# A two-layer vision block on eight cores: layer 1's TensorE filters as exact small-tile products, and 14 tail taps moved to TensorE

### What does this kernel compute?

```python
def _L1_conv_ref(x, ...):
    xn = layernorm over channels of x
    qkv = dwconv(einsum('bchw,oc->bohw', xn, w_qkv), w_dw, None, 1)     # 3x3, each channel by itself
    q, k, v = jnp.split(qkv, 3, axis=1)
    attn = relu(einsum('bhcn,bhdn->bhcd', qn, kn) * temperature)        # qn, kn: normed rows
    LP = relu(four quarters of v's channels, pooled to 1, 3, 5, 7 squared and resized back)
    HP = jnp.concatenate([dwconv(v_img[:, :72], conv3_w, conv3_b, 1),   # 3x3
                          dwconv(v_img[:, 72:144], conv5_w, conv5_b, 2),# 5x5
                          dwconv(v_img[:, 144:], conv7_w, conv7_b, 3)]) # 7x7
    crpe = qn * HP + LP
    out = Ch ** (-0.5) * einsum('bhcd,bhdn->bhcn', attn, v) + crpe
    return einsum('bchw,oc->bohw', out, w_proj)
x = x + _L0_conv_ref(_gn(x), ...)
x = x + _L1_conv_ref(_gn(x), ...)
```

### What was edited?

The split into upper and lower parts goes, for the value image, for the weights of layer 1's filters and for the attention product of the outputs. In its place stands one padded float32 image `vv`, with `vvs`, a copy by DMA of its lower half with the partitions swapped. The inner taps become 64x64 tiles, four side by side (two taps ahead of the gram loop, one each in its blocks 0, 2 and 4), and the edge taps become 128x64 products, two side by side, all ahead of the gram loop; half of the edge sums go to a bank of their own and reach the HP sum through ScalarE (`eb`) and VectorE. Of the tail's 49 taps 14 go to TensorE (`tail_taps`, on `vtp` and a moved copy `vts`, four 64x64 tiles of 256 pixels side by side), VectorE keeps 22 and GpSimd 13; GpSimd adds its products onto the TensorE sum. All filter diagonals are built by GpSimd in layer 0. The pooled image LP is no longer added by VectorE to the main tile's sum: it goes into the outputs as a product of its own. The diff, cut to its core:

```diff
-V_TAPS = 26
+V_TAPS, N_G = 22, 13
 NV_INNER = 4
 V_LAST1 = (V_TAPS - 2) // 2 * 2 + 1
-G_TAPS = list(range(V_TAPS, 49))
+G_TAPS = list(range(V_TAPS, V_TAPS + N_G))
+T_TAPS = list(range(V_TAPS + N_G, 49))
...
-EDGES_LATE = 8
+INNER_FIRST = 2
+GRAM_INNER = (0, 2, 4)
...
+            sy.dma_start(vts[C1:C0, :, :], vtp[0:C1, QR:SR, :]).then_inc(vts_ready, 16)
+            sy.dma_start(vts[0:C1, :, :], vtp[C1:C0, 0:QR + 6, :]).then_inc(vts_ready, 16)
...
+            sy.dma_start(vvs[0:C1, :, :], vv[C1:C0, HR:VP, :]).then_inc(vvs_ready, 16)
+            sy.dma_start(vvs[C1:C0, :, :], vv[0:C1, HR:VP, :]).then_inc(vvs_ready, 16)
+            flat = vv[C1:C0, :, :].rearrange("p row col -> p (row col)")
+            for at, size, moved in ((0, EDGE_A, 4 * VP), (EDGE_A, EDGE_B, 4)):
+                sy.dma_start(edge[0:C1, at:at + size], flat[:, moved:moved + size]).then_inc(edges_copied, 16)
+                sy.dma_start(edge[C1:C0, at:at + size], flat[:, 0:size]).then_inc(edges_copied, 16)
...
+            diagonals(dt, vec[:, V_HP1 + T_TAPS[0]:V_HP1 + 49], s_diag)
+            diagonals(dn[:, 0], vec[:, V_HP0:V_HP0 + len(P_INNER)], s_diag)
+            diagonals(dn[:, 1], swapped[:, 9:], s_diag)
+            diagonals(de, vec[:, V_HPE:V_HPE + 8], s_diag)
...
-            diagonals(dh, V_HP0, len(P_INNER), s_dh)
-            diagonals(de, V_HPE, 8, s_de, ident2[:, :])
...
-            for n in range(1, len(G_TAPS)):
+            for n in range(len(G_TAPS)):
                 gp.wait_ge(products_ready, n + 1)
-                if n > 1:
-                    gp.wait_ge(products_added, n - 1)
-                gp.tensor_tensor(acc, products[0] if n == 1 else acc, products[n % RING], ALU.add).then_inc(products_added, 1)
+                if n == 0:
+                    for i in range(2):
+                        ps.wait_taken(gp, ("tt", i))
+                else:
+                    gp.wait_ge(products_added, n)
+                gp.tensor_tensor(acc, acc, products[n % RING], ALU.add).then_inc(products_added, 1)
...
-            def conv_taps(outs, diag, taps, src, parts, start, stop):
-
-                last = None
-                for k, (dy, dx) in enumerate(taps):
-                    for part in parts:
-                        for hf, bank in outs:
-                            rows = slice(dy + HR * hf, dy + HR * hf + HR)
-                            last = mm(bank[:, :], diag[:, part, k, :], src[:, rows, dx:dx + W], start=(start and k == 0 and part == 0),
-                                      stop=(stop and k == len(taps) - 1))
+            def inner_taps(hp, taps, stop=False):
+
+                for k in taps:
+                    dy, dx = P_INNER[k]
+                    for hf, src in enumerate((vv, vvs)):
+                        for i in range(2):
+                            own, out = slice(C1 * i, C1 * i + C1), C1 * (i ^ hf)
+                            last = mm(hp[hf][out:out + C1, :], dn[own, hf, k, :], src[own, dy:dy + HR, dx:dx + W], start=(k == 0), stop=False)
                 return last
 
-            def edge_tap(k, outs, part, weight_parts, stop=False):
-
-                dy, dx = (EDGE_ROWS + EDGE_COLS)[k]
-                at = slice(0, EDGE_A) if k < len(EDGE_ROWS) else slice(EDGE_A, EDGE_A + EDGE_B)
-                src = edge[:, part, at].rearrange("p (row col) -> p row col", col=VP)
-                for weight_part in weight_parts:
-                    for hf, bank in outs:
-                        rows = slice(dy + HR * hf, dy + HR * hf + HR)
-                        last = mm(bank[:, :], de[:, weight_part, k, :], src[:, rows, dx:dx + W], start=False, stop=stop)
-                return last
-
-            def pool_values(hp):
+            def edge_taps(hp, sums):
+
+                for k, (dy, dx) in enumerate(EDGE_ROWS + EDGE_COLS):
+                    at = slice(0, EDGE_A) if k < len(EDGE_ROWS) else slice(EDGE_A, EDGE_A + EDGE_B)
+                    src = edge[:, at].rearrange("p (row col) -> p row col", col=VP)
+                    mm(hp[0][C1:C0, :], de[:, k, :], src[:, dy:dy + HR, dx:dx + W], start=False, stop=False)
+                    last = mm(sums[0:C1, :], de[:, k, :], src[:, dy + HR:dy + 2 * HR, dx:dx + W], start=(k == 0), stop=(k == 7))
+                last.then_inc(ps.filled(("edges",)), 1)
+
+            def tail_taps():
+
+                banks = [ps.claim(pe, ("tt", i)) for i in range(2)]
+                for n, k in enumerate(T_TAPS):
+                    dy, dx = divmod(k, 7)
+                    for i, q, src, row in ((0, 0, vtp, 0), (1, 0, vts, 0), (0, 1, vts, 0), (1, 1, vtp, QR)):
+                        own = slice(C1 * i, C1 * i + C1)
+                        last = mm(banks[i][C1 * q:C1 * q + C1, 0:QR * W], dt[own, n, :], src[own, row + dy:row + dy + QR, dx:dx + W],
+                                  start=(n == 0), stop=(n == len(T_TAPS) - 1))
+                        if n == len(T_TAPS) - 1 and q == 1:
+                            last.then_inc(ps.filled(("tt", i)), 1)
...
-                    if j >= 3:
-                        own = range(2) if j == 3 else range(2, len(P_INNER))
-                        ps.wait_taken(pe, ("cv", V0, 1))
-                        conv_taps(hp, dh[:, :, own[0]:], P_INNER[own[0]:own[-1] + 1], vl, (0,), False, False)
...
-                    if b == EDGES_LATE:
-                        pe.wait_ge(edges_copied[1], 64)
...
-                        edge_tap(b, hp, 0, (0, 1))
-                        if b >= EDGES_LATE:
-                            edge_tap(b - EDGES_LATE, hp, 1, (0,))
+                    if b in GRAM_INNER:
+                        k = INNER_FIRST + GRAM_INNER.index(b)
+                        last = inner_taps(hp, (k,))
+                        if k == len(P_INNER) - 1:
+                            last.then_inc(hp_ready, 1)
...
-                values = ((lambda hf: gtu[:, :], lambda hf: inside(vh, hf)), (lambda hf: gtu[:, :], lambda hf: inside(vl, hf)),
-                          (lambda hf: gtl[:, :], lambda hf: inside(vh, hf)))
                 tail_terms = lambda hf: tail_w[:, hf, :], lambda hf: tails[:, hf, :]
                 terms = lambda hf: wps[:, 0, :], lambda hf: hpd[:, HR * hf:HR * hf + HR, :]
-                pe.wait_ge(gt_ready, 3)
-                ready = ((gt_ready, 3), (gt_ready, 3), (ps.freed(("gt",)), ps.place[("gt",)][1] + 1))
-                for n in range(3):
-                    add(*values[n], lambda hf: ready[n], start=(n == 0))
+                pooled_terms = lambda hf: wps[:, 0, :], lambda hf: lpr0[:, HT * hf:HT * hf + HT]
+                ready = lambda hf: (ps.freed(("lp", 0, hf)), ps.place[("lp", 0, hf)][1] + 1)
+                add(*pooled_terms, ready, start=True)
                 ps.claim(pe, ("y", "tail"))
-                add_tail(lambda hf: gt_tail[:, :], lambda hf: vp[:, 1 + HR * hf:1 + HR * hf + HR, 1:1 + W], start=True)
+                add_tail(lambda hf: wps[:, 0, C0:C], pooled_terms[1], start=True)
+                pe.wait_ge(gt_ready, 4)
+                add(lambda hf: gtu[:, :], lambda hf: inside(vv, hf), lambda hf: (gt_ready, 4))
+                add_tail(lambda hf: gt_tail[:, :], lambda hf: inside(vv, hf))
...
+            pe.wait_ge(s_diag, len(T_TAPS) + 2 * len(P_INNER) + 8)
+            pe.wait_ge(vts_ready, 32)
+            tail_taps()
+            pe.wait_ge(vtp_ready, 3)
+            for hf in HALVES:
+                ps.wait_taken(pe, ("cv", V0, hf))
+            pool_values()
             hp = [ps.claim(pe, ("hp", hf)) for hf in HALVES]
-            pe.wait_ge(s_dh, 2 * len(P_INNER))
-            hp = list(enumerate(hp))
-            pe.wait_ge(vh_ready, 1)
-            conv_taps(hp[:1], dh, P_INNER[:2], vh, (0, 1), True, False)
-            pe.wait_ge(vh_ready, 2)
-            conv_taps(hp[1:], dh, P_INNER[:2], vh, (0, 1), True, False)
-            conv_taps(hp, dh[:, :, 2:], P_INNER[2:], vh, (0, 1), False, False)
-            pe.wait_ge(s_de, 16)
-            pe.wait_ge(vtp_ready, 3)
-            pe.wait_ge(vp_ready, 2)
-            pool_values(hp)
+            pe.wait_ge(vvs_ready, 32)
+            inner_taps(hp, range(INNER_FIRST))
+            sums = ps.claim(pe, ("edges",))
+            pe.wait_ge(edges_copied, 64)
+            edge_taps(hp, sums)
             gram(hp)
             spread_pooled()
-            for own in hp:
-                for k in range(8 - EDGES_LATE, 8):
-                    last = edge_tap(k, [own], 1, (0,), k == 7)
-                last.then_inc(ps.filled(("hp", own[0])), 1)
-                if own[0] == 0:
-                    spread_tail()
-                    weigh_projection()
+            spread_tail()
+            weigh_projection()
...
+            affine(eb[0:C1, :, :], image(X0[0:C1, 0:HT]), 0.0, vec[0:C1, V_HB:V_HB + 1]).then_inc(eb_ready, 1)
+            for i in range(2):
+                bank = ps.wait_full(act, ("tt", i))
+                copy(hpt[2][:, QR * i:QR * i + QR, :], image(bank[:, 0:QR * W])).then_inc(ps.freed(("tt", i)), 1)
...
```

(144 more changed lines are left out.)

19 lines of the change are left out of this document (3 added, 16 removed).

### Where does the old version spend its time?

One profiled execution on the slowest core, in us unless ns is written; L12 is line 12 of the kernel. 1 busy time (PEld: TensorE's weight loads), 2 busy tenths in 40 slices (PEclk: granted clock), 3 DMA queues, 4 the chain that ended last, 5 costly groups with the idle time before them and its releaser, 6 DMA issues.

```text
span 200.6 us, 3651 instructions; the slowest of 8 cores (198.4 to 200.6 us)
## 1 busy us (share of the span) xinstructions
PE 173.8 (87%) x1342; PEld 135.2 (67%) x1342; DVE 148.2 (74%) x340; ACT 106.8 (53%) x216; POOL 96.9 (48%) x149
## 2 busy tenths in 40 slices
PE   0399999999999999999977989994999199998491
PEld 0298878897899888878966867532776188754120
DVE  0757963999888996978275699998996998204953
ACT  0075775188739662500047436989089955877000
POOL 8011692008030300091149990499568998739600
PEclk9999969999999999999999999998899859999979
DMA  5998000000000000000000001000896000000004
GB/s 141 283 295 287 27 3 2 3 3 2 3 3 0 3 0 2 0 0 3 0 0 0 0 3 46 19 2 0 166 196 136 0 0 0 0 0 3 2 0 157
DMA packets 2628, 8.98 MB, mean 45 GB/s; under 512 B 393, under 2 KB 542, under 8 KB 2610
## 3 DMA queue, kind: packets, MB, share of 16 engines
q1 hardware_dynamic: 2610, 8.74, 16.6%
HBM read 5.17 MB, written 0.79 MB: 30 GB/s over the span
## 4 chain that ended last, share of the span: by engine, by line
PE 63%; ACT 15%; DVE 9%; issue 4%; DMA 3%; POOL 2%; SPq 0%; DVEq 0%; ACTq 0%; POOLq 0%
PE bank L588 56%; DMA first_constants<-in_first 3%; PE bank L731 2%; ACT h L1200 2%; ACT hp L1200 2%; DVE bst L1306 2%; PE bank L665 2%; ACT raw L1116 2%; POOL image L572 1%; PE bank L873 1%; ACT hp L1169 1%; ACT h L1169 1%; ACT v_tokens L1013 1%; DVE hp_vector L1616 1%; DVE hp_vector L1619 1%
## 5 line engine op out<-in xcount | busy, mean ns | idle before, releaser
L588 PE MATMUL bank<-first_constants 128*128 128x128 f32 x108 | 15.3, 297 | 8.5 <-DMA first_constants<-in_first 8.5
L519 POOL TENSOR_TENSOR rs<-ve,neg_half 128x2 f32<-128x2 f32 x12 | 8.5, 706 | 25.5 <-DVE ve L1300 25.1
L588 PEld LDWEIGHTS bank<-first_constants 128*128 128x128 f32 x108 | 13.9, 207 | 8.6 <-DMA first_constants<-in_first 8.5
L588 PE MATMUL bank<-v_edges,diag_hp_edges 128*128 128x512 f32 x48 | 15.9, 466 | 0.0
L579 POOL TENSOR_TENSOR hp_tail<-hp_tail,h 128x512 f32<-128x512 f32 x10 | 13.2, 1323 | 5.4 <-ACT h L1200 4.1
L572 POOL TENSOR_TENSOR image<-image,h 128x512 f32<-128x512 f32 x8 | 10.1, 1294 | 11.6 <-ACT h L1169 11.6
L1531 DVE SCALAR_TENSOR_TENSOR bank<-vt_padded,first_constants,bank 128x512 f32<-128x512 f32 x23 | 15.4, 750 | 0.0
L579 POOL TENSOR_TENSOR hp_tail<-hp_tail,hp 128x512 f32<-128x512 f32 x11 | 14.3, 1300 | 1.8 <-ACT hp L1200 0.5
L1092 ACT ACTIVATE hid<-bank,bias 128x512 f32<-128x512 f32 x12 | 8.1, 685 | 8.2 <-PE bank L588 8.1
L1509 DVE SCALAR_TENSOR_TENSOR image<-raw,first_constants,image 128x512 f32<-128x512 f32 x16 | 12.0, 816 | 0.1
L588 PEld LDWEIGHTS bank<-v_edges,diag_hp_edges 128*128 128x128 f32 x48 | 9.5, 214 | 2.4 <-issue 0.8
(11 more groups left out here) (280 smaller groups left out, 533.9 us busy)
## 6 DMA issues: line engine op xcount, KB each, us to landing
late_constants<-in_late SPq DMA_DIRECT2D x1, 996.0 KB
w_in<-in_w SPq DMA_DIRECT2D x1, 768.0 KB, 10.6
wqkv_in<-in_wqkv SPq DMA_DIRECT2D x1, 704.0 KB, 8.6
wl_in<-in_wl SPq DMA_DIRECT2D x1, 640.0 KB, 14.6
v_edges<-v_upper SPq DMA_DIRECT2D x2, 315.0 KB, 5.4
v_edges<-v_lower SPq DMA_DIRECT2D x2, 315.0 KB, 5.8
v_edges<-v_upper SPq DMA_DIRECT2D x2, 288.0 KB, 3.6
v_edges<-v_lower SPq DMA_DIRECT2D x2, 288.0 KB, 6.0
```

What stands on the lines that cost most here:

```text
L519: chain.done(gp.tensor_tensor(rs[:, h, own], ve[:, h, own], neg_half[:, own], ALU.pow))
L588: return pe.matmul(dst, lhsT, rhs, start=start, stop=stop, skip_group_check=True)
```

### How fast was the old version?

| | |
|---|---|
| device time, median of 3 runs | 204.53 us (202.12 to 206.1) |
| profiled execution: its own time | 202.45 us |
| span of its slowest core (core 0) | 200.6 us |
| busy in the span: PE, VectorE, ScalarE, GpSimd | 173.8, 148.2, 106.8, 96.9 us |
| PE busy and mean granted clock, 140 to 150 us | 9.69 us, 0.91 |
| 150 to 160 us | 5.84 us, 0.95 |
| 160 to 170 us | 10.00 us, 0.71 |
| 170 to 180 us | 10.00 us, 1.00 |
| 180 to 190 us | 6.35 us, 0.98 |
| 190 to 201 us | 6.43 us, 0.81 |

### What was predicted before the run?

The kernel was taken as bound by turns, by TensorE's filters and by what ScalarE and VectorE hand it. Little ahead of the gram loop, minus 3.5 us inside and minus 7 us after made minus 10.5 us: 194 us, range 189 to 200.5.

### What happened to the run time?

Run time went down by 5.0%.

The changed kernel takes 193.72 us (median of 4 runs, 193.3 to 194.62) against 204.58 us for the kernel before, measured beside it (4 runs, 202.12 to 206.1): a ratio of 0.950, 95% interval 0.9388 to 0.9613. Medians are over all runs and ratios over the fast ones alone, as an execution now and then is slow (194.62 and 206.1 us here, 224.35 us once with the edges made twice), so a ratio is not always the quotient of two medians. The profiled execution took 193.32 us, on its slowest core a span of 190.2 us; its cores ran at a mean granted clock of 0.968 to 0.987, those of before at 0.956 to 0.981.

What follows compares the result with a forecast made beforehand.

Steps and rivals of the forecast that it cites:

- The small tiles were priced by the value convolution: TensorE's filters: 0.88 us a whole-image tap, 0.46 us a tail tap; edges about 7 to 7.6 us, 14 tail taps 6.4 us.
- The inner taps were priced too low: Layer 1's five inner taps on TensorE: predicted to fall to 4.4 us.
- little would be won ahead of the gram loop: Before the gram loop: tail taps and edges now run ahead of it, its first copy near 159 us again.
- the gram loop would shrink by 3.5 us: Inside the gram loop: edges of about 10.6 us give way to three inner taps of 2.6 us; minus 3.5 us.
- ScalarE's copy and product, 1.2 us a block, would set its pace: Inside the gram loop: ScalarE's copy and product, about 1.2 us a block, set the pace once the edges are out.
- the clock only as a danger: Waits for moved images or shorter bursts lower TensorE's clock; edges, gram and outputs take half as long again: 208 us.
- TensorE would need 7 us less from the gram loop's end to its own end: Gram's end to TensorE's end: 22.7 us before; afterwards spreading, weighing and output products take 15.7 us; minus 7 us.
- the spreading and weighing: Between the gram loop's end and the output products: about 4.5 us.
- the outputs: End of the kernel on TensorE: four groups of output products at 2.8 us, 1.7 us and 1.1 us for the tail.
- VectorE's sums would end ahead of TensorE: After the gram loop: VectorE's sums, without four taps and both splits, end ahead of TensorE; no separate size given.
- The adds taken from GpSimd: Tail sums: GpSimd loses ten adds of 1.32 us; no gain in kernel time was stated for them.
- The product of the pooled image was counted as 2.8 us on the path: Outputs on TensorE: output products come in four groups at 2.8 us each, counted in the 15.7 us to the end.

### Why was the prediction right, and which of its steps were off?

The main cause: TensorE's filters of layer 1 were on the path, and in the new form they cost less and stand elsewhere. Three float32r products a tap had cost TensorE 15.9 us for the edge taps (14.5 us where the clock stayed at 1.00), two thirds of its products inside the gram loop and the rest between that loop and the outputs; one exact float32 product a tap, on tiles run side by side, costs 7.2 us, and all of it now stands ahead of the loop. With everything changed but the tail split (the 14 tail taps on TensorE) the kernel took 196.2 us, 3.6% less than before; the tail split on top brought 193.7 us. The other way round, making every exact edge product twice put 7.0 us back into the stage ahead of the gram loop and 5.3 us into the time: with edges that cost nearly what they did before, at the new place, the kernel took 199.0 us, 2.4% less than before. So about half of the gain hangs on the price of the edge taps. How much of the 3.6% is the lower price, how much the new place, and how much the exact attention product and the end of VectorE's splits, which came with it, was not separated by a run.

Point by point:

- The small tiles were priced by the value convolution (0.88 us a tap of the whole image, 0.46 us a tail tap), and this held: 0.90 us an edge tap (7.2 us for eight), 0.45 us a tail tap (6.3 us for 14). The Trainium skill, TensorEngine Tiling (Array Packing), "Available Configurations" and "Key Properties", has four 64x64 tiles or two 128x64 tiles in the array, which work in parallel; the trace agrees, since 36 records of 588 ns in each of the value convolution's two groups cover the same 7.9 us. The inner taps were priced too low, 4.4 us against a measured 5.3 us: the three that stand alone inside the gram loop take 1.1 us each.
- That little would be won ahead of the gram loop held: its first token copy comes 58.3 us behind layer 1's start, after 58.2 us before. Ahead of the value transposes the upper inner taps (6.6 us) and TensorE's wait of 2.5 us for their split image have given way to the tail taps (6.3 us), 2.3 us less in all; behind them stand the edges (2.4 us more).
- That the gram loop would shrink by 3.5 us, because ScalarE's copy and product, 1.2 us a block, would set its pace, came near in size and was wrong in mechanism. The loop shrank by 4.3 us, and by the run with the old kernel's wait filled 1.5 us of that is TensorE's clock. ScalarE sets the pace only at the start: its first three copies follow each other at 1.0 us, but over the loop its copies wait 1.8 us for TensorE, more than the 0.8 us that TensorE waits for them, and the last three have no product between them, as the 13 are used up. The copies in the changed kernel (busy us, mean ns, then the wait ahead of them and for what):

```profile
...
L1018 ACT ACTIVATE qk_tokens<-bank 128x384 f32<-128x384 f32 x8 | 3.9, 484 | 1.8 <-PE bank L880 1.8
...
```

As to the clock: before, TensorE waited 4.1 us for ScalarE's first token copy and was granted 0.50 in the window from 162 to 164 us that followed; now the edges fill that time and the clock stays at 1.00. The waits of TensorE on one core from 140 us on (total us, times, longest), before:

```profile
...
PE bank L588 <- ACT qk_tokens L1013: 4.1, 1, 4.1
PE bank L588 <- DVE hp_vector L1619: 2.9, 2, 2.2
...
```

and in the changed kernel, with its clock in the same windows:

```profile
...
PE bank L594 <- ACT qk_tokens L1018: 0.8, 2, 0.5
PE bank L594 <- ACT hn L1255: 0.4, 1, 0.4
PE bank L594 <- ACT v_tokens L1018: 0.3, 1, 0.3
```

```profile
...
156.00:158.00 2.00, 2.00 (x12) 1.00 0.00 0
158.00:160.00 2.00, 1.90 (x14) 1.00 0.00 0
160.00:162.00 2.00, 1.56 (x15) 1.00 0.01 4
162.00:164.00 2.00, 2.00 (x22) 1.00 0.00 0
...
```

With the wait of the old kernel filled by 15 products whose results nobody uses, its loop took 12.0 us instead of 13.5 us. The prediction had named the clock only as a danger (waits for moved images would lower it, 208 us); it went the other way.
- That TensorE would need 7 us less from the gram loop's end to its own end was too much: 4.8 us. The 22.7 us that the prediction took for before were read from the slowest core, whose last products ran at a lower clock; the median of the cores is 21.4 us. On the other side the spreading and weighing take 4.9 us instead of 4.5 us, and the outputs 11.75 us instead of 11.2 us. That VectorE's sums would end ahead of TensorE held: TensorE has no wait for VectorE left in the changed kernel's list above.
- The adds taken from GpSimd, ten by the prediction, nine in the profiles (22 before, 13 after), stood there as relief without a price. They have one, but only behind the new form: with the tail split undone GpSimd's adds end near 183 us and hold TensorE's last products, 2.5 us of the time. On the old kernel the tail split alone changed the time by +0.4% (0 to 0.8%): its products on TensorE put the values 4.3 us later, the end became only 3.3 us shorter, and VectorE's sums had to wait for the late edge products and the weighed projection anyway.
- The product of the pooled image was counted as 2.8 us on the path, and it takes 3.0 us there, but whether it is worth having was not weighed. With the two adds back on VectorE the stage behind the gram loop was 1.0 us shorter and the kernel took 191.3 us: TensorE is the bound there, and VectorE, whose two adds take 0.69 us each, has room.

That 194 us were predicted and 193.7 us measured is closer than the steps were. The predicted terms are 0, 3.5 and 7 us, 10.5 us in all; by the stages the profiled executions show 0.1 us lost ahead of the loop and 4.3 and 4.8 us won, about 9 us. The medians of the runs lie 10.9 us apart, since the profiled execution of the kernel before, 202.45 us, was among its faster ones (median 204.58 us). So the direction and the rough size came from the reason given, cheaper filters on the path, and the closeness to 0.3 us is luck.

### What carries over to other kernels?

A product split into three single-pass ones to save an exact one has to be priced against the exact one on small tiles: with diagonal weights, 64x64 tiles four at a time or 128x64 tiles two at a time gave an exact tap of the whole image for 0.9 us, where three float32r products with two halves each took 1.8 us at a granted clock of 1.00, and 2.0 us with part of them at 0.50. A move that relieves other engines is worth what the next bound leaves of it: the same 14 taps were worth nothing on the old kernel and 2.5 us on the new one, so parts of a change are to be timed on top of each other and alone. Once TensorE has become the bound at the end, work given to it there to spare another engine should be given back.

### What did the runs show of the hardware?

A wait of TensorE of 4.1 us was followed on the old kernel by a granted clock of 0.50, and filling that one wait moved much of the low clock to the next wait, later in the kernel: of 1.5 us won in the loop 1.2 us were lost again at the end in the profiled execution, and over all runs the time fell by 0.8%. That next wait was the same in both, 2.2 us for VectorE's sums ahead of the same six products: on core 6 these took 2.13 us in the old kernel, at 1.00, and 3.63 us with the earlier wait filled, at 0.50 to 0.65. Why the same wait is followed by one level here and by the other there, no run shows.

VectorE's add of two SBUF images of 128x512 takes 1.58 us beside a GpSimd add (timeline of the kernel before; start us, us):

```profile
...
184.07 1.74 POOL L579 TENSOR_TENSOR hp_tail<-hp_tail,h 128x512 f32<-128x512 f32 x1
...
184.78 1.58 DVE L1619 TENSOR_TENSOR hp_vector<-hp_vector,hn 128x512 f32<-128x512 f32 x1
...
```

and 0.69 us with the pooled image put back on VectorE in the changed kernel, where GpSimd has ended at 170.23 us:

```profile
...
172.22 0.69 DVE L1610 TENSOR_TENSOR hp_vector<-hp_vector,hn 128x512 f32<-128x512 f32 x1
...
```

The Trainium skill, SBUF — State Buffer, "🔬 SBUF: two separate sides", says that such an operation and a GpSimd operation exclude each other on a shared pair of ports for a whole instruction; the trace agrees, as VectorE's add, begun at 184.78 us, ends 0.55 us behind GpSimd's end at 185.81 us.
